# A gated cross-attention kernel: the gate's context half by combined weights, its token half ahead of the context

**Profiler page.** The page is one execution under the profiler, slowest core; times in us unless marked ns, Lnnn a source line. Parts: engine busy times, 40 slices in busy tenths (PEclk is TensorE's granted clock), DMA queues, the critical chain, the costliest instruction groups (busy, mean ns, idle before and its releaser), DMA issues.

```text
span 897.9 us, 18267 instructions
## 1 busy us (share of the span) xinstructions
PE 849.0 (95%) x7811; PEld 709.2 (79%) x7811; DVE 592.1 (66%) x955; ACT 460.7 (51%) x724; POOL 397.7 (44%) x180
## 2 busy tenths in 40 slices
PE   3789999999999999999999999999999999999987
PEld 2478878888878888888888888888887778888775
DVE  6666688867848888677588886756787612043363
ACT  3465555656635556575356665735554441234352
POOL 2155555555645556566256565663566550000000
PEclk9699999999999999999999999999999999999999
DMA  9000001000000010000000000000001500001100
GB/s 273 24 1 1 1 1 38 1 2 1 2 1 1 1 38 2 1 1 2 1 2 1 1 1 2 1 2 1 1 2 39 166 1 0 1 1 37 38 24 23
DMA packets 19842, 16.67 MB, mean 19 GB/s; under 512 B 930, under 2 KB 18739, under 8 KB 19763
## 3 DMA queue, kind: packets, MB, share of 16 engines
q1 hardware_dynamic: 19474, 15.25, 5.8%
q10 hardware_dynamic: 288, 0.27, 0.1%
HBM read 14.46 MB, written 1.05 MB: 17 GB/s over the span
## 4 chain that ended last, share of the span: by engine, by line
PE 78%; DVE 12%; ACT 5%; issue 2%; POOL 1%; DMA 1%; POOLq 0%; DVEq 0%
PE psum L1239 21%; PE psum L1253 16%; PE psum L338 14%; PE psum L1204 6%; PE psum L1162 3%; PE psum L1268 3%; PE psum L1017 3%; PE psum L1031 3%; PE psum L1104 3%; DVE mx L871 2%; DVE k_lo L860 2%; DVE ot L901 1%; PE psum L1259 1%; POOL acc L435 1%; ACT k_hi L591 1%
## 5 line engine op out<-in xcount | busy, mean ns | idle before, releaser
L435 POOL TENSOR_TENSOR acc<-acc,ring 128x1024 f32<-128x1024 f32 x128 | 306.6, 2396 | 18.7 <-POOL acc L435 0.5
L871 DVE TENSOR_REDUCE mx<-psum 128x2 f32<-128x800 f32 (+2 forms) x256 | 245.5, 990 | 88.4 <-PE psum L1204 80.6
L614 ACT ACTIVATE ring<-psum 128x1024 f32<-128x1024 f32 x192 | 196.8, 1026 | 67.6 <-PE psum L1239 61.0
L430 POOL TENSOR_TENSOR acc<-ring 128x1024 f32<-128x1024 f32 x32 | 76.6, 2394 | 283.9 <-ACT ring L614 283.9
L1253 PE MATMUL psum<-ring,v 128*64 128x256 f32 (+1 forms) x1664 | 186.7, 381 | 1.7
L1253 PEld LDWEIGHTS psum<-ring,v 128*64 128x64 f32 (+1 forms) x1664 | 116.7, 137 | 61.0 <-DVE k_lo L860 3.8
L1239 PE MATMUL psum<-nm,maskrow 64*128 64x256 f32 (+1 forms) x832 | 124.1, 294 | 0.6 <-ACT ring L614 0.6
L1239 PE MATMUL psum<-q_hi,k_hi 64*128 64x256 f32 (+1 forms) x832 | 117.3, 278 | 0.0
L1239 PE MATMUL psum<-q_lo,k_hi 64*128 64x256 f32 (+1 forms) x832 | 117.0, 277 | 0.0
L1239 PE MATMUL psum<-q_hi,k_lo 64*128 64x256 f32 (+1 forms) x832 | 117.0, 277 | 0.0
L608 ACT COPY od<-psum 128x512 f32<-128x512 f32 x32 | 18.8, 587 | 172.3 <-PE psum L1259 172.3
(11 more groups left out here) (151 smaller groups left out, 1371.2 us busy)
## 6 DMA issues: line engine op xcount, KB each, us to landing
nat<-in_ctx_dram SPq DMA_DIRECT2D x8, 768.0 KB
w<-in_L_xattn_W_dram SPq DMA_DIRECT2D x2, 1024.0 KB, 8.1
ring<-in_L_xattn_Wkv_dram SPq DMA_DIRECT2D x2, 512.0 KB, 10.1
wq<-in_L_xattn_Wq_dram SPq DMA_DIRECT2D x1, 1024.0 KB, 10.2
wo<-in_L_xattn_Wo_dram SPq DMA_DIRECT2D x1, 1024.0 KB, 11.1
out_dram<-t_res SPq DMA_DIRECT2D x8, 128.0 KB, 1.8
mask<-in_mask_BxS_bk_dram SPq DMA_DIRECT2D x4, 200.1 KB, 6.9
xs<-in_x_dram SPq DMA_DIRECT2D x3, 256.0 KB, 6.7
```

The costliest lines, as they stand in the source:

```text
L430: nc.gpsimd.tensor_tensor(acc[:, :, :, :], ring[:, 0, :, :, :], ring[:, 1, :, :, :], ALU.add)\
L435: nc.gpsimd.tensor_tensor(acc[:, :, :, :], acc[:, :, :, :], ring[:, g, :, :, :], ALU.add)\
L614: nc.scalar.activation(ring[:, g, :, :, :], score_set[m % 2].rearrange("p (h i q) -> p h i q", h=2, i=2), ACT.Exp).then_inc(S["p_ready"], 1)
L871: nc.vector.tensor_reduce(mx[:, t, :, c], pair[:, :, 0:min(c1, KEYS) - c0], axis=AX.X, op=ALU.max).then_inc(S["m_max"], 1)
```

**Starting point.**

| | before |
|---|---|
| median of three executions | 901.36 us |
| span of the profiled execution | 897.9 us |
| mean granted TensorE clock in it | 0.990 |
| PE busy | 849.0 us (95%) |
| DVE busy | 592.1 us (66%) |
| ACT busy | 460.7 us (51%) |
| POOL busy | 397.7 us (44%) |

**Reference program.**

```python
def _L1_xattn_ref(hidden_states, memory, W_mem, W_gate, b_gate, norm_w):
    memory_proj = einsum('bme,de->bmd', memory, W_mem)          # W_mem: 256 x 128
    scores = einsum('bnd,bmd->bnm', hidden_states, memory_proj) / sqrt(256)
    attn = softmax(scores, axis=-1)
    memory_context = einsum('bnm,bmd->bnd', attn, memory_proj)
    gate_input = concatenate([hidden_states, memory_context], axis=-1)
    gate = sigmoid(einsum('bnf,df->bnd', gate_input, W_gate) + b_gate)   # W_gate: 256 x 512
    fused = hidden_states + gate * memory_context
    return _rmsnorm(fused, norm_w)
```

**Patch.** W_mem and the gate's context half are multiplied with each other once, into `wctx`: its left half is the turned W_mem, its right half the product. One matmul from `t_u` then gives both the context and the gate's context half, 512 columns in one bank. The gate's token half is a product of its own, written ahead of the context; DVE adds the bias to it (`t_gx`). DVE scales both halves of the context's bank by the reciprocal of the softmax sum and adds `t_gx` to the second. The transposes of the context, ACT's copy of them and the bias matmuls are gone. Tanh reads SBUF now. In the second round the first pieces of both lanes' media are taken ahead of the later pieces. Names of semaphores and tiles are left out of this diff.

```diff
         w1 = ph("w1", [P, DT, FF])
         raw_wg = ph("raw_wg", [P, DT, 2 * DIM])
         wm = ph("wm", [P, DT, MED])
-        bgate = ph("bgate", [1, DIM])
+        bgate = ph("bgate", [P, DIM])
         wg = ph("wg", [P, 2 * DT, DIM])
-        wmt = ph("wmt", [MED, DIM])
+        wctx = ph("wctx", [MED, 2 * DIM])
         w2 = ph("w2", [P, FT, DIM])
         normw = ph("normw", [P, DIM])
         nat1 = ph("nat1", [P, KT, MED])
...
         lane_bank = [[lane_psum[lane][:, 512 * i:512 * (i + 1)] for i in range(4)] for lane in range(LANES)]
         assert BANK["A", 6] == 0 and BANK["A", 7] == BANK["R", 7] == 3 and BANK["O", 0] == 2
         turn_psum = [score_set[1][:, 0:512], score_set[1][:, 512:1024], aux[0], aux[1]]
-        gate_psum, wmt_psum = score_set[0], aux[3][:, 256:512]
+        gate_psum, wctx_psum = score_set[0], aux[0]
         first_hidden = psum[:, 2560:3584]
         ff2_psum = [aux[2], aux[3], aux[2], aux[3]]
         x2t_bank = [aux[0], aux[0], lane_bank[0][0], lane_bank[1][0]]
         gm_bank = [aux[1], aux[1], lane_bank[0][0], lane_bank[1][0]]
         PIECES = [(0, 1024), (1024, 1536), (1536, KEYS)]
+        MEDIA_ORDER = [[(0, 0), (0, 1), (0, 2), (1, 0), (1, 1), (1, 2)], [(0, 0), (1, 0), (0, 1), (0, 2), (1, 1), (1, 2)]]
 
 
         PER = {"media_in": 32,
...
             for dst, src in (
                 (raw_wg[:, :, :], W_gate.rearrange("(t p) n -> p t n", p=P)),
                 (wm[:, :, :], W_mem.rearrange("(t p) n -> p t n", p=P)),
-                (bgate[:, :], b_gate.rearrange("(a n) -> a n", a=1)),
+                (bgate[:, :], b_gate.rearrange("(a n) -> a n", a=1).broadcast_to([P, DIM])),
             ):
                 sp.dma_start(dst, src).then_inc(S["gate_weights_in"], 16)
             for dst, src in (
...
             def tanh(it, lane):
 
                 for t in range(QT):
-                    need(act, ("gate_psum", lane), it, QT, t + 1)
-                    nc.scalar.activation(gate_s[lane][:, t, :], lane_bank[lane][3 - t][:, 0:DIM],
+                    need(act, ("ctx_ready", lane), it, QT, t + 1)
+                    nc.scalar.activation(gate_s[lane][:, t, :], gate_s[lane][:, t, :],
                                          ACT.Tanh, scale=0.5).then_inc(S["gate_ready", lane], 1)
 
             def softmax(it, lane, t):
...
 
                 need(act, ("u_psum", lane), it, 1, 1)
                 nc.scalar.copy(uts[lane][:, :], lane_bank[lane][3][:, 0:TOK]).then_inc(S["u_ready", lane], 1)
-
-            def context_in(it, lane):
-
-                need(act, ("ct_psum", lane), it, 1, 1)
-                nc.scalar.copy(cts[lane][:, :, :], lane_bank[lane][2].rearrange("p (t q) -> p t q", t=DT))\
-                    .then_inc(S["ct_ready", lane], 1)
 
             def finish(it, lane):
 
...
                             .then_inc(S["v_in"], 1)
                     elif kind == "R":
                         upto(act, "r_full", b, n + 1)
-                        if order is LAST and n == PAIRS - 1:
-                            nc.scalar.copy(wmt[:, :], wmt_psum).then_inc(S["wmt_ready"], 1)
                         nc.scalar.copy(nm[:, :], bank[:, 0:TOK]).then_inc(S["nm_in"], 1)
                     elif kind == "D":
                         upto(act, "ad_full", b, n + 1)
...
             memory_hi(1)
             for it in range(ROUNDS):
                 if it:
-                    tanh(it - 1, 0)
-                media_hi(it, 0, 0)
-                if it:
-                    tanh(it - 1, 1)
-                media_hi(it, 0, 1)
-                media_hi(it, 0, 2)
-                for piece in range(len(PIECES)):
-                    media_hi(it, 1, piece)
+                    for lane in range(LANES):
+                        tanh(it - 1, lane)
+                for lane, piece in MEDIA_ORDER[it]:
+                    media_hi(it, lane, piece)
                 for t in range(QT):
                     for lane in range(LANES):
                         softmax(it, lane, t)
...
                 if it < ROUNDS - 1:
                     for lane in range(LANES):
                         memory_hi(LANES * (it + 1) + lane)
-                for lane in range(LANES):
-                    context_in(it, lane)
             for lane in range(LANES):
                 tanh(ROUNDS - 1, lane)
                 finish(ROUNDS - 1, lane)
...
 
             def context(it, lane):
 
+                need(dve, ("gx_ready", lane), it, 1, 1)
+                for t in range(QT):
+                    need(dve, ("ctx_psum", lane), it, QT, t + 1)
+                    bank = lane_bank[lane][2 + t]
+                    nc.vector.tensor_scalar(cxs[lane][:, t, :], bank[:, 0:DIM], l1rec[lane][:, t:t + 1], None, ALU.mult)
+                    nc.vector.scalar_tensor_tensor(gate_s[lane][:, t, :], bank[:, DIM:2 * DIM], l1rec[lane][:, t:t + 1],
+                                                   gxs[lane][:, t, :], ALU.mult, ALU.add)\
+                        .then_inc(S["ctx_ready", lane], 1)
+
+            def gate_of_tokens(it, lane):
+
+                if it == 0 and lane == 0:
+                    dve.wait_ge(S["gate_weights_in"], 16 * 3)
                 need(dve, ("l1_exp", lane), it, QT, QT)
                 tail_step(nc.vector.reciprocal(l1rec[lane][:, :], l1den[lane][:, :]))
-                need(dve, ("ctx_psum", lane), it, 1, 1)
-                for t in range(QT):
-                    last = nc.vector.tensor_scalar(cxs[lane][:, t, :], lane_bank[lane][1][:, t * DIM:(t + 1) * DIM],
-                                                   l1rec[lane][:, t:t + 1], None, ALU.mult)
-                last.then_inc(S["ctx_ready", lane], 1)
+                need(dve, ("gx_psum", lane), it, 1, 1)
+                nc.vector.tensor_tensor(gxs[lane][:, :, :], lane_bank[lane][1].rearrange("p (t d) -> p t d", t=QT),
+                                        bgate[:, :].unsqueeze(1).broadcast_to([P, QT, DIM]), ALU.add)\
+                    .then_inc(S["gx_ready", lane], 1)
 
             def fuse(it, lane):
 
...
                 nc.vector.memset(mts_hi[lane][:, KEYS:KPAD].bitcast(F32), 0.0)
                 nc.vector.memset(mts_lo[lane][:, KEYS:KPAD].bitcast(F32), 0.0).then_inc(S["pad_ready", lane], 1)
             normalised(BATCH - 1)
+            dve.wait_ge(S["wctx_psum"], 1)
+            nc.vector.tensor_copy(wctx[:, :], wctx_psum).then_inc(S["wctx_ready"], 1)
             ff_sum(0)
             ff_sum(1)
             memory_lo(0)
             memory_lo(1)
             ff_sum(2)
             for it in range(ROUNDS):
-                for piece in range(len(PIECES)):
-                    media_lo(it, 0, piece)
-                media_lo(it, 1, 0)
-                if it == 0:
-                    ff_sum(3)
-                media_lo(it, 1, 1)
-                if it:
-                    media_lo(it, 1, 2)
+                for lane, piece in MEDIA_ORDER[it]:
+                    if it or (lane, piece) != (1, 2):
+                        media_lo(it, lane, piece)
+                    if it == 0 and (lane, piece) == (1, 0):
+                        ff_sum(3)
                 maximum(it, 0, 0)
                 if it == 0:
                     media_lo(it, 1, 2)
...
                     for lane in range(LANES):
                         result(it - 1, lane)
                 for lane in range(LANES):
-                    context(it, lane)
                     if it < ROUNDS - 1:
                         memory_lo(LANES * (it + 1) + lane)
+                    gate_of_tokens(it, lane)
+                for lane in range(LANES):
+                    context(it, lane)
             for lane in range(LANES):
                 fuse(ROUNDS - 1, lane)
                 mean_square(ROUNDS - 1, lane)
...
             def turn_gate_weights():
 
                 upto(pe, "p_ready", BATCH - 1, (PAIRS - 1) * GROUPS)
+                pe.wait_ge(S["gate_weights_in"], 16 * 3)
                 for f in range(2 * DT):
                     for t in range(DT):
                         last = nc.tensor.transpose(gate_psum[:, f * DIM + t * P:f * DIM + (t + 1) * P],
...
 
                 pe.wait_ge(S["x2_ready"], i + 1)
                 if i == 0:
-                    pe.wait_ge(S["ff_zt"], 3)
+                    pe.wait_ge(S["wctx_ready"], 1)
                 elif i == 1:
                     pe.wait_ge(S["x2t_ready"], 1)
                 transpose_tokens(x2t_bank[i], xs[:, i, :, :]).then_inc(S["x2t_psum"], 1)
...
                               start=(t == 0), stop=(t == KT - 1))
                 last.then_inc(S["u_psum", lane], 1)
 
+            def combine_weights():
+
+                pe.wait_ge(S["wg_ready"], 1)
+                pe.wait_ge(S["ff_zt"], 3)
+                for t in range(DT):
+                    nc.tensor.transpose(wctx_psum[:, t * P:(t + 1) * P], wm[:, t, :], ident[:, :])
+                for t in range(DT):
+                    last = mm(wctx_psum[:, DIM:2 * DIM], wm[:, t, :], wg[:, DT + t, :], start=(t == 0), stop=(t == DT - 1))
```

(62 more changed lines are left out.)

**Forecast.** The prediction took TensorE to bound the first round's end and DVE the kernel's last microseconds. It summed 901.36 - 5.7 (first round) + 2.0 (feed-forward) - 0.95 (end) = 896.7 us, between 894.6 and 899.6.

**Outcome.** The edit hardly moved the run time (-0.49%).

| | before | changed |
|---|---|---|
| median | 902.38 us (900.8 to 903.49) | 897.87 us (896.06 to 898.43) |
| span of the profiled execution (its own time) | 897.9 us | 896.1 us (897.97) |
| mean granted TensorE clock in it | 0.990 | 0.984 |
| PE busy | 849.0 us | 841.9 us |
| DVE busy | 592.1 us | 598.1 us |

The medians are of six executions each. The ratio is 0.9951, with a 95% interval of 0.9936 to 0.9965: 4.5 us faster, between 3.2 and 5.8.

A forecast was written before the change was run, and what follows sets the result against it.

The forecast's parts named there:

- The first round's end is bound by TensorE: First round: TensorE done near 841.8 instead of 847.56, DVE's first maximum near 844.9 instead of 850.58; 5.7 us off.
- A product of 512 columns costs twice one of 256: First round's TensorE list: a product of 512 columns should cost 0.86 us, twice one of 256.
- The bias matmul takes about 0.62 us: First round's gates on TensorE before the change: a bias takes about 0.62 us with its changeover, two products 0.86.
- The combination adds 1.1 us of work: Feed-forward: 1.1 us of work, about 1.2 idling behind DVE's copy and sum, 0.25 leaving an earlier stage; 2.0 us added.
- TensorE ends over 6 us earlier: Kernel's end: DVE scales eight tiles from 882.6 to 886.2, fusing ends near 892.2 instead of 893.16; 0.95 us off.
- The rival: First round's gain eaten by DVE and ACT, feed-forward cost remains: 902.4 us or slower; chances 0.08 within 0.2%, 0.05 slower.

**Why the prediction was right, and which term was off.**

The change made the kernel faster by 4.5 us (902.38 to 897.87, ratio 0.9951). The main cause is that the gate's bias matmuls left TensorE. With only the bias moved from TensorE to DVE, and the waits that go with it, the kernel took 898.44 us against 901.72, ratio 0.9960. With the bias put back on TensorE and all else as changed, it took 903.33 us, ratio 1.0017, slower than the kernel before. All the other parts together (combined weights, no transposes, early token half) only pay for themselves once the bias is gone: by the lengths of the stretches in which the kernels differ, they cost 1.5 us net with the bias on TensorE, and with the bias on DVE they bring about 0.9 (5.06 less 4.11). The forecast's mechanism held stage by stage; the term that was off is the end of the kernel, forecast at 0.95 us and measured at 1.48.

- *The first round's end is bound by TensorE, and its shorter list takes 5.7 us off.* Right: from the end of the media sums to the second round's first maximum the kernel took 22.35 us before and 16.54 after, 5.81 less. The bias matmuls are 3.27 us of it, by the kernel with the bias put back. The other 2.54 are the rest of the change: no transposes of the context, no wait for DVE ahead of them, one product of 512 columns (0.87 us) for the context's and the gate's three of 256 (1.29), and the early token half. Putting the token half behind the contexts again gave back 0.71 us, and the old order of the media pieces nothing (16.52 us); the shares of the others were not measured one by one. The chain now leaves TensorE for DVE 5.2 us after the media sums.
- *A product of 512 columns costs twice one of 256.* Right: 0.87 us against 0.43.
- *The bias matmul takes about 0.62 us with its changeover.* The 0.62 is only what the chain puts on it; the product behind it also takes 1.06 us instead of 0.86. With 0.82 us a bias, four biases are 3.28, which is what putting them back added in either round (3.27 and 3.28). The forecast did not suffer, since it subtracted whole chains rather than single products, but it did not see that this was the largest piece.
- *The combination adds 1.1 us of work and 1.2 us of idling in the feed-forward, and 0.25 us leave an earlier stage: +2.0.* Right in mechanism: 1.10 us of work, 1.13 us in which TensorE waited for DVE's sum, and 0.2 more for transposes that no longer follow other work, +2.43, less 0.2 earlier: +2.2 in all. That the sum stood behind DVE's copy of the combined weights was 0.72 us of it: with the sum first the stretch took 2.59 us instead of 3.31.
- *TensorE ends over 6 us earlier, but DVE holds the end, so only 0.95 us come off.* This is the term that was mis-sized: from the second round's media sums to the last root (POOL's, for the norm) it is 14.93 us instead of 16.41, so 1.48. The eight scalings ended 7.8 us after the media sums, where 7.9 was forecast. But DVE fused both tiles of a lane in 1.6 to 1.7 us, as tanh had been done for both. Before, with a wait for tanh between the tiles, the fusing of one tile took 0.88 us, so 1.8 for two; the forecast's end of lane 1's fusing, 892.2 us, comes out only with that price. This comes once for each lane and is some 0.4 of the missing 0.5 us. The rest of the step is right: putting 3.3 us back on TensorE there moved the end by all of it, since TensorE still sets when DVE's scalings begin: with the four biases put back the stretch took 18.21 us instead of 14.93.
- *The rival, that DVE and ACT eat the first round's gain,* came about in a small part only. TensorE's last media transpose ended 18.0 us after the media sums before and 11.4 after, 6.6 us less, of which the first maximum kept 5.8. DVE carries the chain after the token halves, but its scalings keep step with TensorE's contexts: those end at 839.05 + 1.74 + 4 x 0.87 = 844.27 us, the last scaling at 845.13.

The sum of 896.7 us started from a median of 901.36; the median beside the result was 902.38. From 902.38 the forecast's -4.65 would give 897.7, against 897.87 measured. That this is so close is in part luck: the stages gave -5.1 us, with the first round 0.1 and the end 0.5 better than forecast and the feed-forward 0.2 worse, and the difference of the medians is sure only to about 1.3 us.

**What to carry to other kernels.**

Look for matmuls with a single row among full ones. Price them by the gap between the full products around them, not by their own duration; if the accumulated result passes through DVE anyway, add the bias there, and where it doesn't, a bias of 128 rows is the smaller edit: here it returned 2.8 us where moving the bias to DVE returned 4.1, by the lengths of the stretches. Before a wait is added to the list of an engine that works in order, ask what stands behind it: here one copy ahead of an old sum cost 0.7 us of TensorE's time. And where runs differ by chance at their start, compare the lengths of stretches between two named instructions: they agreed to 0.02 us where the times of one kernel scattered by nearly 5.

**What the runs showed of the hardware.**

One row costs more than 128. A one-row product of 256 columns in fp32 took 0.62 us and another 0.20 behind it; the same product with 128 rows took 0.43 us and nothing behind it. The weight loads themselves are nearly equally long (182 ns for one row, 190 for 128), but each load at a change between one row and 128 came 0.33 us late.

Not every change of the row count does this, and not only a change of the row count. A product of 65 rows among those of 128 costs nothing extra: the 13 products of a media sum, one of them with 65 rows, took 5.62 us, 0.43 each. And where the kernel before changes between tiles of 128 x 128 and of 128 rows x 64 columns, all with 128 rows, the loads are as late (timeline of PEld):

```profile
731.34 5.38 PEld L1253 LDWEIGHTS psum<-ring,v 128*64 128x64 f32 x52 [0.33 <-issue]
737.11 3.32 PEld L1017 LDWEIGHTS psum<-t_zt,w 128*128 128x128 f32 x16 [0.39 <-issue]
```

The eight full products behind that change took 3.65 us on the chain, and 3.46 behind other full tiles: 0.19 more, as behind the one-row bias. Why these changes are dear and 65 rows are not is open.

The Trainium skill, page "TensorE: Matmul & The Clock Gate", section "Why this matters for your kernels", says that a single product with K=32 takes as long as one with K=128. No run here had K=32; with K=1 among full products the traces show 0.82 against 0.43 us. The Trainium skill, page "TensorE: Matmul & The Clock Gate", section "Step-by-step: what each phase is for", says that the time of a weight load goes by columns and not by rows. The loads' durations agree (182 and 190 ns). The Trainium skill says in the same section that loads are pulled ahead of running matmuls when the row groups don't conflict or the background buffer takes them. That the one-row load was not pulled ahead may be a case of that rule, which no run here tells.

Much of the kernel's scatter seems to be set at its start. Between 40 and 50 us one profiled execution was granted 0.99 of the clock and the other 0.59, after both had run at half clock (1.2 GHz) from 30 to 40; TensorE had been busy for 6.48 of those ten microseconds in both. The second was 3.1 us behind at about 50 us and still 3.1 behind at 765. Over the 24 executions of the kernel before that were timed beside the experiments, those with a mean clock of 0.989 or 0.990 took 899.3 to 901.2 us, and those with 0.985 to 0.987 took 902.3 to 904.0.
